# Latent scores by query tile, four heads in 32 columns each, with f32 keys and queries

## What was changed

The latent heads get the form of the shared ones: units 4 to 7 are now one query tile each, against 512, 384, 256 and 128 keys, with the four heads in 32 rows each of the one bank. As each head has its own keys, a unit is four matmuls with 32 query columns as the stationary operand, each writing to its own 32 partitions. They are plain f32 matmuls, one for each head in place of three fp32r ones, so the latent keys are kept as one f32 copy (two buffers of it, by group) and are not split; the turned queries are kept in f32 as well, and their high and low half, still used by the shared heads, are made from that copy. Masks, exponentials, scalings, turns and the copies behind them take the shorter width, one mask table is left, and the order lists are written anew. TensorE waits at the first latent unit of a group for all four latent keys of it.

```diff
@@ buffers
-        lk_hi, lk_lo = (sb(n, [P, HG, S], F32R) for n in ("lk_hi", "lk_lo"))
+        lk = sb("lk", [P, 2, HG, S], F32)
-        qT_hi, qT_lo = (sb(n, [P, 2, P, HG], F32R) for n in ("qT_hi", "qT_lo"))
+        qT_hi, qT_lo = (sb(n, [P, 2, TT, HG, SUB], F32R) for n in ("qT_hi", "qT_lo"))
+        qT_even = sb("qT_even", [P, TT, HG, SUB], F32)
...
+        qT_f = (qT_even, sb("qT_odd", [P, TT, HG, SUB], F32))
@@ the keys of a unit
         def keys_of(s):
-            u = s % UNITS
-            return P * (TILE_OF[u] + 1) if u < HG else S
+            return P * (TILE_OF[s % HG] + 1)
...
@@ GpSimd, key_lo: called for the 8 shared keys only
-                    hi, lo = (k_hi[:, i], k_lo[:, i]) if i < KVH else (lk_hi[:, i % HG], lk_lo[:, i % HG])
-                    nc.gpsimd.tensor_tensor(lo, turned[:, i % 2], hi.bitcast(F32),
+                    nc.gpsimd.tensor_tensor(k_lo[:, i], turned[:, i % 2], k_hi[:, i].bitcast(F32),
                                             ALU.subtract).then_inc(key_lo_done, 1)
@@ ScalarE, key_hi and the turned queries
-                    dest = k_hi[:, i] if i < KVH else lk_hi[:, i % HG]
-                    nc.scalar.activation(dest, turned[:, i % 2], ACT.Copy).then_inc(key_hi_done, 1)
+                    nc.scalar.activation(k_hi[:, i], turned[:, i % 2], ACT.Copy).then_inc(key_hi_done, 1)
...
                 if name == "qT_hi":
                     g = a[0]
+                    act.wait_ge(qT_f_done, g + 1)
+                    nc.scalar.activation(qT_hi[:, g % 2], qT_f[g % 2][:], ACT.Copy).then_inc(qT_hi_done, 1)
+                if name == "qT_f":
+                    g = a[0]
                     act.wait_ge(qT_ready, g + 1)
-                    nc.scalar.activation(qT_hi[:, g % 2], heads_last(BANK[VALUES if g else 0]),
-                                         ACT.Copy).then_inc(qT_hi_done, 1)
...
+                    nc.scalar.activation(qT_f[g % 2][:], by_tile(BANK[VALUES if g else 0][:]),
+                                         ACT.Copy).then_inc(qT_f_done, 1)
@@ VectorE, rope: the sum goes straight to the latent keys
+                    sum_at = lk[:, g % 2, h]
                     if h == 0:
                         dve.wait_ge(qT_ready, g + 1)
+                        if g > 1:
+                            dve.wait_ge(scores_ready, UNITS * (g - 1))
...
-                nc.vector.tensor_tensor(turned[:, b], turned[:, b], turn[:, b], ALU.add).then_inc(rope_sum, 1)
+                nc.vector.tensor_tensor(sum_at, turned[:, b], turn[:, b], ALU.add).then_inc(rope_sum, 1)
@@ VectorE, mask and the low half of the turned probabilities
-                    table = shared_mask[:, S - n:S] if s % UNITS < HG else mask_sb[:]
                     nc.vector.tensor_tensor_reduce(
-                        out=probs[:, s % 2, 0:n], in0=BANK[SCORES][:, 0:n], in1=table, scale=-SCALE, scalar=3.4e38,
+                        out=probs[:, s % 2, 0:n], in0=BANK[SCORES][:, 0:n], in1=mask_sb[:, S - n:S], scale=-SCALE, scalar=3.4e38,
...
-                    nc.vector.tensor_copy(pT_last[:, h], BANK[PROBS][:, S - SUB:S])
-                    nc.vector.tensor_tensor(pT_lo[:, :, h], own_slots(BANK[PROBS]), pT_hi[:, :, h].bitcast(F32),
+                    if keys_of(s) == S:
+                        nc.vector.tensor_copy(pT_last[:], BANK[PROBS][:, S - P:S])
+                    nc.vector.tensor_tensor(own_slots(pT_lo, s), own_blocks(s), own_slots(pT_hi, s).bitcast(F32),
                                             ALU.subtract).then_inc(pT_lo_done, 1)
@@ TensorE, scores
                     if u == 0:
                         pe.wait_ge(qT_lo_done, g + 1)
-                    pe.wait_ge(key_lo_done, g + 1 if u < HG else KVH + HG * g + u - HG + 1)
+                    if u == HG:
+                        pe.wait_ge(qT_f_done, g + 1)
+                        pe.wait_ge(rope_sum, KVH + HG * (g + 1))
+                    if u < HG:
+                        pe.wait_ge(key_lo_done, g + 1)
                     pe.wait_ge(*((masked, s) if s else (v_done, TT)))
-                    n = keys_of(s)
+                    n, i = keys_of(s), TILE_OF[u % HG]
                     if u < HG:
-                        at = SUB * TILE_OF[u]
-                        queries = [t[:, g % 2, at:at + SUB].rearrange("p n h -> p (n h)") for t in (qT_hi, qT_lo)]
-                        keys = [t[:, g, 0:n] for t in (k_hi, k_lo)]
+                        queries = [t[:, g % 2, i].rearrange("p h t -> p (h t)") for t in (qT_hi, qT_lo)]
+                        last = product(BANK[SCORES][:, 0:n], queries, [t[:, g, 0:n] for t in (k_hi, k_lo)], True, True)
                     else:
-                        queries = [t[:, g % 2, :, u - HG] for t in (qT_hi, qT_lo)]
-                        keys = [t[:, u - HG] for t in (lk_hi, lk_lo)]
-                    product(BANK[SCORES][:, 0:n], queries, keys, True, True).then_inc(scores_ready, 1)
+                        for h in range(HG):
+                            last = nc.tensor.matmul(BANK[SCORES][SUB * h:SUB * (h + 1), 0:n], qT_f[g % 2][:, i, h],
+                                                    lk[:, g % 2, h, 0:n], start=True, stop=True)
+                    last.then_inc(scores_ready, 1)
@@ order: words of the six lists moved, for example
-ON_VECTOR = ("q7").split()
+ON_VECTOR = ("lo5").split()
```

More of the change, by code:

```diff
@@ L51 @@
 SHARED_SLOTS = 13
-OWN_SLOTS = 12
+OWN_SLOTS = 10
 QP = KT * D // 4
@@ L59 @@
 START = (
[4 rows of a table removed]
[4 rows of a table added]
 )
 FIRST = (
[6 rows of a table removed]
[5 rows of a table added]
 )
 MIDDLE = (
[9 rows of a table removed]
[8 rows of a table added]
 )
 LATE = (
[7 rows of a table removed]
[7 rows of a table added]
 )
 LAST = (
[4 rows of a table removed]
[4 rows of a table added]
 )
 TAIL = (
[6 rows of a table removed]
[6 rows of a table added]
 )
 PERIODS = (FIRST, *(MIDDLE for _ in range(KVH - 2)), LATE, LAST)
-ON_VECTOR = ("q7").split()
+ON_VECTOR = ("lo5").split()
 LAST_ON_VECTOR = ("lo3 lo4 lo6").split()
-START_ON_VECTOR = ("k01 k02 k03 k05 k10 k11 lq3 q05 q06 v04 v10 v11").split()
+START_ON_VECTOR = ("k03 k04 k05 k07 k11 k12 k13 k17 lq1 lq3 q03 v03 v05 v06 v07 v13 v15").split()
 FIXED = {
@@ L244, with program @@
 SCHEDULE = list(schedule())
-def program(nc, weights, lv_weights, xs, x_rows, x_last, ctx_rows, ffn_weights, cos, sin, q_cos, q_sin, own_mask, tile_mask, ident,
+def program(nc, weights, lv_weights, xs, x_rows, x_last, ctx_rows, ffn_weights, cos, sin, q_cos, q_sin, tile_mask, ident,
             quant, out):
@@ L262, in sb @@
             return nc.alloc_sbuf_tensor_at(name, list(shape), dt, offset=at)
-        cos_sb, sin_sb, mask_sb = (sb(n, [P, S], F32) for n in ("cos_sb", "sin_sb", "mask_sb"))
+        cos_sb, sin_sb = (sb(n, [P, S], F32) for n in ("cos_sb", "sin_sb"))
         q_cos_sb, q_sin_sb, ident_sb = (sb(n, [P, HD], F32) for n in ("q_cos_sb", "q_sin_sb", "ident_sb"))
         ident_b, ones_r = sb("ident_b", [P, P], BF16), sb("ones_r", [P, P], F32R)
-        shared_mask = sb("shared_mask", [P, S], F32)
+        mask_sb = sb("mask_sb", [P, S], F32)
         row_min, row_sum, row_inv = (sb(n, [P, 2], F32) for n in ("row_min", "row_sum", "row_inv"))
@@ L292, in program @@
         pT_heads = sb("pT_heads", [P, SHARED_SLOTS, HG * SUB], F32)
-        pT_last = sb("pT_last", [P, HG, SUB], F32)
+        pT_last = sb("pT_last", [P, HG * SUB], F32)
         xT_at = place[0]
-        pT_hi, pT_lo = (sb(n, [P, OWN_SLOTS, HG, SUB], F32R) for n in ("pT_hi", "pT_lo"))
+        pT_hi, pT_lo = (sb(n, [P, OWN_SLOTS, HG * SUB], F32R) for n in ("pT_hi", "pT_lo"))
         y = sb("y", [P, Y_SLOTS, HG, P], F32)
@@ L348, in program @@
         q_ready, q_read, q_roped = sem("q_ready"), sem("q_read"), sem("q_roped")
-        qT_ready, qT_hi_done, qT_lo_done = sem("qT_ready"), sem("qT_hi_done"), sem("qT_lo_done")
+        qT_ready, qT_hi_done, qT_lo_done, qT_f_done = (sem(n) for n in ("qT_ready", "qT_hi_done", "qT_lo_done", "qT_f_done"))
         scores_ready, masked, exped = sem("scores_ready"), sem("masked"), sem("exped")
@@ L411, in own_columns, with by_tile @@
         def own_columns(t, j):
[L412 to L420, removed]
+            return t[:, TT * j:(TT - 1) * j + TT].rearrange("p n c -> p (n c)")
+        def by_tile(bank):
+            return bank.rearrange("p (h i t) -> p i h t", h=HG, i=TT)
         def pair_of(i):
@@ L430, in to_head, with own_slots, own_blocks @@
             return t.rearrange("p h (i t) -> p i h t", i=TT)
-        def own_slots(bank):
-            return bank[:, 0:SUB * OWN_SLOTS].rearrange("p (n t) -> p n t", t=SUB)
+        def own_slots(t, s):
+            i = TILE_OF[s % HG]
+            return t[:, i:TT * i + 1:TT - 1] if i < TT - 1 else t[:, i:OWN_SLOTS:TT - 1]
+        def own_blocks(s):
+            n = min(keys_of(s) // P, TT - 1)
+            return BANK[PROBS][:, 0:P * n].rearrange("p (n c) -> p n c", c=P)
         block = ctx.enter_context(nc.Block())
@@ L463, in _ @@
```

(51 more changed lines are left out.)

## The computation

```python
q = (x @ w_q).reshape(bsz, q_len, H, HD).transpose(0, 2, 1, 3)
lq = x @ w_lq
lk = (lq @ w_lk).reshape(bsz, q_len, LH, HD).transpose(0, 2, 1, 3)
lv = (x @ w_lv).reshape(bsz, q_len, LH, HD).transpose(0, 2, 1, 3)
...
lk = _apply_rope(lk, cos, sin)
...
def _causal_attn(q, k, v, scale):
    s = jnp.einsum('bhqd,bhkd->bhqk', q, k) * scale
    mask = jnp.tril(jnp.ones((q.shape[2], k.shape[2]), dtype=bool))
    s = jnp.where(mask[None, None], s, jnp.finfo(s.dtype).min)
    p = jax.nn.softmax(s, axis=-1)
    return jnp.einsum('bhqk,bhkd->bhqd', p, v)
attn = _causal_attn(q, k, v, SCALE)
lat = _causal_attn(q, lk, lv, SCALE)
...
return attn @ w_o + lat @ w_lo
```

## The kernel as it stood

| what | us |
| --- | --- |
| time, median of 3 runs | 595.18 |
| lowest and highest of them | 594.86, 595.18 |
| the profiled execution's own time | 576.97 |
| span of its slowest core | 575.1 |
| TensorE matmul busy | 563.6 |
| TensorE weight load busy | 488.3 |
| VectorE busy | 383.9 |
| GpSimd busy | 359.7 |
| ScalarE busy | 323.3 |

### Its profile

How to read it: one execution, slowest core, us unless ns; L and a number is a source line. 1 busy time by engine, 2 the same in 40 slices (tenths; PEclk the granted TensorE clock), 3 DMA queues, 4 the chain that set the end, 5 groups by cost and what they waited for, 6 DMA issues and landing times.

```text
span 575.1 us, 9077 instructions; the slowest of 8 cores (571.2 to 575.1 us)
## 1 busy us (share of the span) xinstructions
PE 563.6 (98%) x3126; PEld 488.3 (85%) x3126; DVE 383.9 (67%) x687; ACT 323.3 (56%) x626; POOL 359.7 (63%) x266
## 2 busy tenths in 40 slices
PE   7999999999999999999999999999999999999996
PEld 4888887887998899889888998998899889889785
DVE  3349988888657564754676866567655895656775
ACT  4433455565644655665466746665675565589440
POOL 3247795694475676667485977595676674645700
PEclk8999999999999999999999999999999999999999
DMA  7953374474265447535658567776436575673201
GB/s 190 285 173 95 114 197 133 148 238 129 58 219 166 126 112 227 193 113 164 200 182 263 149 193 219 230 213 197 131 113 219 185 267 179 217 252 124 78 1 38
DMA packets 49582, 96.76 MB, mean 168 GB/s; under 512 B 5632, under 2 KB 6016, under 8 KB 48512
## 3 DMA queue, kind: packets, MB, share of 16 engines
q1 hardware_dynamic: 49536, 96.17, 54.6%
HBM read 95.62 MB, written 0.52 MB: 167 GB/s over the span
## 4 chain that ended last, share of the span: by engine, by line
PE 90%; POOL 3%; DMA 2%; ACT 2%; DVE 1%; issue 1%; POOLq 0%; SPq 0%; DVEq 0%; ACTq 0%
PE bank L975 23%; PE bank L977 23%; PE bank L976 23%; PE bank L1150 9%; PE bank L1110 4%; PE bank L1120 3%; POOL w_lo L515 3%; PE bank L1139 2%; PE bank L1186 1%; DMA w_raw<-weights 1%; DMA w_raw<-xs 1%; PE bank L1208 1%; PE bank L1064 1%; ACT w_hi L539 1%; ACT wf_sb L612 0%
## 5 line engine op out<-in xcount | busy, mean ns | idle before, releaser
L515 POOL TENSOR_TENSOR w_lo<-w_raw,w_hi 128x512 fp32r<-128x512 f32 x222 | 306.4, 1401 | 167.2 <-ACT w_hi L539 162.3
L539 ACT ACTIVATE w_hi<-w_raw 128x512 fp32r<-128x512 f32 x243 | 147.3, 627 | 88.5 <-PE bank L977 74.5
L975 PE MATMUL bank<-pT_hi,xr_hi 128*128 128x512 f32 (+2 forms) x192 | 66.1, 344 | 0.0
L977 PE MATMUL bank<-pT_hi,xr_lo 128*128 128x512 f32 (+2 forms) x192 | 65.1, 339 | 0.0
L976 PE MATMUL bank<-pT_lo,xr_hi 128*128 128x512 f32 (+2 forms) x192 | 64.7, 337 | 0.0
L1150 PEld LDWEIGHTS bank<-y,w_lv 128*128 128x128 f32 x512 | 62.6, 192 | 2.3
L1150 PE MATMUL bank<-y,w_lv 128*128 128x128 f32 x512 | 64.4, 275 | 0.0
L594 ACT ACTIVATE y<-bank 128x512 f32<-128x512 f32 x64 | 37.9, 593 | 34.5 <-PE bank L1139 34.5
L796 DVE TENSOR_SCALAR probs<-probs,row_inv 128x512 f32<-128x512 f32 (+1 forms) x64 | 55.5, 868 | 2.3
L564 ACT ACTIVATE probs<-probs,row_min 128x512 f32<-128x512 f32 (+1 forms) x64 | 40.9, 639 | 18.6 <-DVE row_min L786 18.4
L521 POOL TENSOR_TENSOR lk_lo<-turned,lk_hi 128x512 fp32r<-128x512 f32 x32 | 43.5, 1358 | 10.2 <-ACT lk_hi L548 10.2
(11 more groups left out here) (201 smaller groups left out, 1318.7 us busy)
## 6 DMA issues: line engine op xcount, KB each, us to landing
w_raw<-weights SPq DMA_DIRECT2D x244, 256.0 KB, 3.4
w_lv<-lv_weights SPq DMA_DIRECT2D x64, 256.0 KB, 4.1
w_raw<-xs SPq DMA_DIRECT2D x16, 256.0 KB, 4.0
ctx_sb<-ctx_rows SPq DMA_DIRECT2D x4, 1024.0 KB, 8.4
wf_sb<-ffn_weights SPq DMA_DIRECT2D x4, 1024.0 KB, 8.8
xr_last<-x_last SPq DMA_DIRECT2D x1, 512.0 KB, 3.9
x_own<-x_rows SPq DMA_DIRECT2D x1, 512.0 KB, 5.3
out<-y_sb SPq DMA_DIRECT2D x2, 256.0 KB, 2.3
```

Source lines behind the costliest of these rows:

```text
L515: nc.gpsimd.tensor_tensor(w_lo[:, s], w_raw[:, n % RAW], w_hi[:, s].bitcast(F32), ALU.subtract).then_inc(lo_pool, 1)
L539: nc.scalar.activation(dest, w_raw[:, n % RAW], ACT.Copy).then_inc(hi_scalar, 1)
L975: nc.tensor.matmul(dst, still[0], move[0], start=start, stop=False)
L977: return nc.tensor.matmul(dst, still[1], move[0], start=False, stop=stop)
```

## Expected

TensorE was taken to bound the kernel. Savings of 26 and 5 us less 17 us of added streaming gave 14 us; 7 given back for switching left 595.2 - 7 = 588 us, range 577 to 616 us.

## On the chip

The edit cost 3.1% of the run time.

| | before | changed |
| --- | --- | --- |
| time, median of 4 runs, us | 595.18 | 593.16 |
| lowest and highest, us | 594.86, 595.29 | 592.97, 593.62 |
| ratio that was computed, 95% interval | | 1.0306 [1.0276, 1.0336] |
| the same changed kernel timed again beside the kernel before, ratio | | 0.9951 [0.9911, 0.9991] |

The medians and the first ratio point opposite ways. In some executions some cores have a granted TensorE clock of about 0.947 and take some 20 us longer. The ratio 1.0306 belongs to changed executions of 593.12 and 592.97 us, which have such cores on both dies; worked back from it, the time of before that they were set against is some 575.4 us, and the kernel before came near that (575.2 to 579.8 us) only in executions without such a core. So the ratio compares clocks and not kernels, and from here on only cores of equal clock are compared.

A forecast was written before the change was run, and what follows sets the result against it.

The forecast's parts named there:

- TensorE binds, the relief of the others is worth nothing: Whole kernel: only TensorE time counts, busy for 563.6 us; work taken from VectorE, ScalarE and GpSimd is worth close to nothing.
- A latent group costs 3.2 us before: Latent scores on TensorE: about 0.8 us a unit, 3.2 us a group of four, 26 us in all, removed.
- Side by side it would be 2.1 us: New f32 latent matmuls: 2.1 us of streaming a group if four heads run side by side, 17 us in all, added.
- 48 fewer turned blocks save 5 us: Latent transposes on TensorE: 16 blocks a group fall to 10, at 0.11 us each, saving 5 us.
- Entering and leaving gives 7 us back: Switching to and from the narrow form 32 times: 0.2 us each, 6 us or 13 if both count; 7 taken.
- The way to the other side: a head's two records in strict order, 614 us, or no overlap, 639 us: Latent matmuls: strict order streams 43 us in all, no overlap 68 us; no separate chances, slower overall 0.42.

## Looking back

### Why the prediction was wrong: the price of each visit to the narrow form

The measured outcome: 593.16 us against 595.18 us before, and 571.4 against 572.9 us on cores at full clock. The forecast was 588 us, a gain of 7 us, with a range of 577 to 616 us, in which the time lies; 52% went to faster, and 42% to slower. That range is so wide that it holds no change and a 3% loss as well, so that the time lies in it says little for the forecast. The ratio of 1.0306 that was computed from the first timing came from unequal clocks; timed again beside the kernel before it was 0.9951 [0.9911, 0.9991].

**The main cause.** A latent unit (the scores of one query tile for four latent heads) is now in the narrow form: four f32 matmuls of 32 query columns each, side by side, in the midst of matmuls over all 128 columns (the full form). The shorter streaming and the fewer turned blocks save 11.4 us, and going into the narrow form and out of it again 32 times, one visit for each latent unit, costs 9.9 us of it. With each latent unit as one f32 matmul over all 128 columns (the scores of three heads left out), same order and same length of streaming, the kernel took 561.5 us at full clock, against 571.4 us as changed and 572.9 us before. That is 0.31 us for each visit.

Step by step:

- *TensorE binds, the relief of the others is worth nothing.* Right. VectorE, ScalarE and GpSimd lost 23, 19 and 50 us of work, and TensorE stayed busy for 98% of the span.
- *A latent group costs 3.2 us before.* Right: summed from start to start over three middle groups it was 3.23 us.
- *Side by side it would be 2.1 us.* The streaming was right, 2.1 us: issuing the matmuls a second time added 16.9 us, where two records for each unit come to 17. The group itself takes 2.70 us, as 0.15 us is lost inside each unit.
- *48 fewer turned blocks save 5 us.* Too much. The turns of a group went from 2.27 to 1.97 us, or 1.78 us in the full form: 0.30 to 0.49 us a group against 0.66 forecast, 2.4 to 3.9 us in all. The 0.11 us a block were read from one run of four blocks that stands ahead of lv matmuls (0.44 us to their start); ahead of an fp32r matmul four blocks take 0.36 us, as in the rows of before (core 1) below, and the average over the 26 blocks of a group was 0.09 us.

```profile
276.46 0.60 PE L1110 MATMUL bank<-ident_sb,probs 128*128 128x128 f32 x4
276.82 0.48 PE L975 MATMUL bank<-w_hi,o_hi 128*128 128x512 f32 x1
```

- *Entering and leaving gives 7 us back.* This is the main step that failed, a cost mis-sized. It was read from what a matmul loses behind turned blocks, 0.2 us, and taken about once a visit; the real price is 0.31 us a visit, 9.9 us in all, in three pieces: about 0.09 us before the unit, 0.15 us in it and 0.1 us behind it, where weights for the next form are loaded only once the unit has ended. A gain of 11.4 us in place of 14, and a cost of 9.9 in place of 7, leave 1.5 us instead of 7.
- *The other work of TensorE* had no term in the sum, and it grew. Even in the full form a middle group spends 0.29 us more on it than before. That fits a count in the traces: an fp32r matmul comes straight behind an f32 one 18 times in a middle group, before 15 times, and with 512 columns it then takes 0.32 us instead of 0.23. The lv matmuls became 0.18 us a group cheaper in the full form. No run isolates either; together with the turned blocks they are why 11.4 us were saved and not 14.
- *The way to the other side: a head's two records in strict order, 614 us, or no overlap, 639 us.* Neither happened. The four matmuls stand in the trace as two records each, and these eight records of 512 columns take 1.00 us; five record times would be 2.1 us.
- *The new order* had no term in the sum. That was right at the end, but only because the order was rewritten: with the new form in the order of the kernel before, ScalarE stood 8.4 us at the new copy of the queries in the first group, and the cores took 577.5 to 582.3 us. With that copy and the two halves made from it moved back, the old order gave 571.5 us, the same as the new one within 0.1 us.

The same account for a middle group, in us from start to start, mean of three groups (core 1 of before, core 3 of the others):

| part of TensorE's time, us | before | changed | latent units in the full form |
| --- | --- | --- | --- |
| latent scores | 3.23 | 2.70 | 2.07 |
| turned probabilities | 2.27 | 1.97 | 1.78 |
| lv, the work behind three of the four units | 6.73 | 6.87 | 6.55 |
| all other work | 41.94 | 42.35 | 42.23 |
| the group | 54.17 | 53.89 | 52.63 |

Of the 1.26 us between the last two columns, half is in the unit itself and half in its neighbours, above all in lv.

### What to carry to other kernels

Price a change of the array's form by the visit: here 0.31 us, nearly as much as two fp32r matmuls of 384 columns cost from start to start (0.17 us each). Narrow units of some 0.4 to 1.0 us, each alone between full-width work, gave most of their gain away here. Units put next to each other should share the price: when the four matmuls of a unit were issued twice, the second four paid only for their streaming. Two different units side by side were not tried. Look for the price beside the unit too, in the loads of its neighbours, and count how often an fp32r matmul comes to stand behind an f32 one. And before a ratio of two timings is explained, compare the granted clocks of the cores behind it: here it said 3% slower for a kernel that is 0.3% faster.

### What the runs showed of the hardware that was not expected

- Four f32 matmuls in 32 columns each stream side by side although each is two records: eight records take two record times and 0.15 us, and eight more add 0.86 us with 512 keys, which is again two record times.
- Eight narrow weight loads are done in 0.16 us, yet the load for the following full-width matmul starts only at that matmul (no weight was loaded for 0.84 us before it), and so at all 32 latent units of a core. With the unit in the full form the load starts 0.43 us ahead at the same place.
- A TensorE that had waited three times within 7 us (2.5, 2.3 and 0.4 us, 5.2 us in sum) was granted 0.66 of its clock over 10 us that begin near the end of the second wait; the stretch with these waits was 8.4 us longer than without them.
- A core at granted clock 0.947 took some 589 to 594 us with either kernel, about 20 us longer than one at 0.997. Which cores were held back changed from one execution to the next, and it was always two neighbours together (0 and 1, 2 and 3, and so on), often while the other two of their die kept the full clock.
